# A twelve-sublayer decoder on eight cores: discarded f32r identity products in TensorE's gaps, and the routing exponential as a power on GpSimd

## The edit

All sublayers draw on one f32r identity made at the start (before, the narrow attentions each made their own). A product of 128 x 128 with 512 columns of it, its result never read, is issued n times by `fill`:

```diff
+    def fill(self, pe, bank, n):
+        identr = self.core.identr
+        for _ in range(n):
+            pe.matmul(bank.rearrange("p (c k) -> p c k", c=NT), identr[:], identr[:].unsqueeze(1).to_broadcast([P, NT, P]),
+                      start=True, stop=True)
...
-    def tensor(self, pe, bank, idle=None, warm=WARM):
-        for _ in range(warm):
-            pe.matmul(bank[:, 0:self.nt * P], self.st.core.const("ident"), self.x[:].rearrange("p t d -> p (t d)"), start=True, stop=True)
+    def tensor(self, pe, bank, idle, before=5):
+        self.st.fill(pe, bank, before)
         for t in range(self.nt):
             pe.wait_ge(self.xn_ready, t + 1)
             ins = pe.transpose(bank[:, t * P:(t + 1) * P], self.st.core.xn[:, t, :], self.st.core.const("ident"))
+            if t < self.nt - 1:
+                self.st.fill(pe, idle, 1)
         ins.then_inc(self.turned, 1)
-        if idle is not None:
-            pe.matmul(idle[:, 0:WARM_N], ...)
+        self.st.fill(pe, idle, 3)
```

Narrow attentions (sublayers 0, 1, 7, 9, 10); the cross ones have `before=2`:

```diff
                         stack_product(pe, ps_p[:, j, 0:SCE], j, 1, high_k, low_k).then_inc(k_stacked, 1)
+                    st.fill(pe, ps_s[:, 1, :], 2)
                     pe.wait_ge(norm.xnT_ready, 1)
                     pe.matmul(ps_s[:, 0, 0:NQ], st.piece("wq"), norm.xnT[:], start=True, stop=True).then_inc(q_made, 1)
+                    st.fill(pe, ps_s[:, 1, :], 6)
                     pe.wait_ge(ku_kept, 1)
...
                 turn_sums(NSTACK - 1)
+                st.fill(pe, ps_p[:, 0, :], 3)
...
                 ins.then_inc(o_turned, 1)
+                st.fill(pe, ps_p[:, 0, :], 3)
                 pe.wait_ge(oT_ready, 1)
...
                 ins.then_inc(out_made, 1)
+                st.fill(pe, ps_p[:, 0, :], 4)
```

The FAVOR attention has 4 after its projections, 2 after each of the last two tiles and 2 more, 3 after the last transposes and 4 at its end. The wide cross attention has `before=8`. The talking attention, in front of each `mix` of its last three units (24 of 64 groups):

```diff
+    TALK_FILL, TALK_FILL_FROM = 4, (NUNIT - 3) * NG
...
                         made = ps_m[:, g % 2, 0:w]
+                        st.fill(pe, ps_m[:, g % 2, :], TALK_FILL if g >= TALK_FILL_FROM else 0)
                         pe.matmul(made, st.piece("pre"), S1[:, g % 2, 0:w], start=True, stop=False)
```

The feed-forwards have 3 in front of the first wait for `x_low` and 4 at their end. In the two gated ones the exponential becomes e to a power on GpSimd, VectorE's routing is cut in two and moved behind the products of experts 0 and 1, and the Silu table is brought at the start:

```diff
 # gpsimd, in the loop over experts
+                    if gated and e == NSPLIT - 1:
+                        pool.wait_ge(lx_ready, 1)
+                        pool.tensor_tensor(e_x[:], core.const("euler").unsqueeze(2).to_broadcast([P, NT, E]), e_x[:],
+                                           ALU.pow).then_inc(ex_ready, 1)
 # scalar
-                if routing in ("given", "argmax"):
-                    st.bring_table(act, ACT.Gelu)
+                st.bring_table(act, ACT.Silu if gated else ACT.Gelu)
...
-                if routing in ("softmax2", "top2softmax"):
-                    act.wait_ge(lx_ready, 1)
-                    act.activation(e_x[:], e_x[:], ACT.Exp).then_inc(ex_ready, 1)
 # vector
+                    if gated and e == 0:
+                        route_first()
+                    if gated and e == 1:
+                        route_rest()
                     if e >= 1:
                         accumulate(e - 1)
```

More of the change, by code:

```diff
@@ L37 @@
 FIRST_SEM = 200
-WARM = 1
-WARM_N = 128
 def columns(*pieces):
@@ L49, in columns @@
     return out, at
-CONST, NCONST = columns(("ident", P), ("head8", NH), ("head64", NH), ("expert_no", E), ("minus_half", NT), ("minus_one", 2), ("later", 8), ("own", SHARE), ("stack_of", 4), ("shift_row", 4), ("row_of", 4), ("spread", 4 * P))
+CONST, NCONST = columns(("ident", P), ("head8", NH), ("head64", NH), ("expert_no", E), ("minus_half", NT), ("euler", 1), ("minus_one", 2), ("later", 8), ("own", SHARE), ("stack_of", 4), ("shift_row", 4), ("row_of", 4), ("spread", 4 * P))
 STACK, ROLES, SHIFT_ROW = 4, 4, 24
@@ L240, in tensor @@
             ins = pe.transpose(bank[:, t * P:(t + 1) * P], self.st.core.xn[:, t, :], self.st.core.const("ident"))
+            if t < self.nt - 1:
+                self.st.fill(pe, idle, 1)
         ins.then_inc(self.turned, 1)
-        if idle is not None:
-            pe.matmul(idle[:, 0:WARM_N], self.st.core.const("ident"), self.x[:, 0:WARM_N // D, :].rearrange("p t d -> p (t d)"),
-                      start=True, stop=True)
+        self.st.fill(pe, idle, 3)
     def scalar(self, act, bank, gamma=None, beta=None):
@@ L330, in narrow_attention @@
         addT_high, addT_low = (st.sb(n, [P, NT, NQ], F32R) for n in ("addT_high", "addT_low")) if prior else (None, None)
-        identr = st.sb("identr", [P, P], F32R)
+        identr = core.identr
         causal, causalT = (st.sb(n, [P, P], F32R) for n in ("causalr", "causalTr")) if rope else (None, None)
@@ L451, in _ @@
                     values()
-                    norm.tensor(pe, ps_m, ps_p[:, 3, :])
+                    norm.tensor(pe, ps_m[:], ps_p[:, 3, :], before=2)
                     pe.wait_ge(spread_kept, NSTACK)
@@ L463, in _ @@
                 else:
-                    norm.tensor(pe, ps_m, ps_p[:, 0, :])
+                    norm.tensor(pe, ps_m[:], ps_p[:, 0, :])
                     st.arrive(pe)
@@ L517, in score @@
                         if u < EACH:
-                            pe.wait_ge(masks_kept, 2)
+                            pe.wait_ge(masks_kept, 1)
                         pe.matmul(bank, mine, KS[:, j, x].rearrange("p g k -> p (g k)"), start=True, stop=False)
@@ L557, in scores_T @@
                         else:
-                            pe.wait_ge(masks_kept, 3 if rope else 1)
+                            if rope:
+                                pe.wait_ge(masks_kept, 2)
                         if prior:
@@ L667, in _ @@
                 st.bring_table(act, ACT.Exp)
-                act.activation(identr[:], ident, ACT.Copy).then_inc(masks_kept, 1)
                 for j in range(NSTACK):
@@ L1043, in _ @@
                 pe.wait_ge(k_kept, -(-NJ // K_BANK))
-                norm.tensor(pe, ps_t[:, 0, :], ps_o[:, 1, :], warm=0 if wide else WARM)
+                norm.tensor(pe, ps_t[:, 0, :], ps_o[:, 1, :], before=8 if wide else 2)
                 pe.wait_ge(v_kept, NV)
@@ L1342, in _ @@
                 st.arrive(pe)
-                norm.tensor(pe, ps_r, ps_y[:, 1, :])
+                norm.tensor(pe, ps_r[:], ps_y[:, 1, :])
                 def route():
@@ L1371, in up @@
                         if i == 0:
+                            if g == 0:
+                                st.fill(pe, ps_y[:, 1, :], 3)
                             pe.wait_ge(x_low_ready, 1)
@@ L1418, in _ @@
                             down(e - 1, range(NT * k // NK, NT * (k + 1) // NK))
+                st.fill(pe, ps_g[:, 1, :], 4)
             @block.scalar
             def _(act):
-                if routing in ("given", "argmax"):
-                    st.bring_table(act, ACT.Gelu)
+                st.bring_table(act, ACT.Silu if gated else ACT.Gelu)
                 st.arrive(act)
@@ L1484, in _, with read_logits @@
                     chain.done(dve.memset(logit[:, :, E:15], -BIG))
+                def read_logits():
                     dve.wait_ge(routed, 1)
@@ L1488, in _ @@
                     chain.wait()
[L1490 to L1522, removed]
+                def exponents():
+                    chain.done(dve.tensor_reduce(small[:, 0, :], logit[:, :, 0:E], AX, ALU.max))
+                    chain.wait()
+                    chain.done(dve.tensor_tensor(e_x[:], logit[:, :, 0:E], small[:, 0, :].unsqueeze(2).to_broadcast([P, NT, E]), ALU.subtract))
+                    chain.wait()
+                    dve.tensor_scalar(e_x[:], e_x[:], -100.0, None, ALU.max).then_inc(lx_ready, 1)
@@ new lines, in softmax, with choose @@
+                def softmax(into):
+                    dve.wait_ge(ex_ready, 1)
+                    chain.done(dve.tensor_reduce(small[:, 1, :], e_x[:], AX, ALU.add))
+                    chain.wait()
+                    chain.done(dve.reciprocal(small[:, 2, :], small[:, 1, :]))
+                    chain.wait()
+                    chain.done(dve.tensor_tensor(into, e_x[:], small[:, 2, :].unsqueeze(2).to_broadcast([P, NT, E]), ALU.mult))
+                    chain.wait()
+                def choose():
+                    for t in range(NT):
+                        chain.done(dve.max(top[:, t, :], logit[:, t, 0:E]))
+                    chain.wait()
+                    chain.done(dve.memset(top[:, :, picks:8], -BIG))
+                    chain.wait()
+                    for t in range(NT):
+                        chain.done(dve.match_replace(hit[:, t, 0:15], top[:, t, :], logit[:, t, :], BIG))
+                    chain.wait()
+                    chain.done(dve.tensor_scalar(hit[:, :, 0:E], hit[:, :, 0:E], BIG, None, ALU.is_ge))
+                    chain.wait()
@@ L1523, in _, with route_first @@
+                def route_first():
+                    read_logits()
+                    if routing == "top2softmax":
                         choose()
@@ L1529, in _, with route_rest @@
                         chain.wait()
-                        e_src = lambda: logit[:, :, 0:E]
```

(36 more changed lines are left out.)

## The program it belongs to

```python
x = x + L0_attn(ln(x))        # 0  rope attention, 16 heads of 8, causal
x = x + L0_xattn(ln(x), ctx)  # 1  cross attention on 77 context rows
x = x + L0_ffn(ln(x))         # 2  8 experts, softmax routing, top 2, gated (SiLU)
x = x + L1_attn(ln(x))        # 3  FAVOR+ attention
x = x + L1_xattn(ln(x), ctx)  # 4  cross attention, 16 heads of 64
x = x + L1_ffn(ln(x))         # 5  8 experts, given routing, GELU
x = x + L2_attn(ln(x))        # 6  talking heads, 64 memory keys, top 64 of each row
x = x + L2_xattn(ln(x), ctx)  # 7  cross attention as in 1
x = x + L2_ffn(ln(x))         # 8  8 experts, argmax routing, GELU
x = x + L3_attn(ln(x))        # 9  attention with a Gaussian prior
x = x + L3_xattn(ln(x), ctx)  # 10 cross attention
x = x + L3_ffn(ln(x))         # 11 8 experts + 1 shared, top 2 then softmax, gated (SiLU)
```

## Where the time went without the edit

| | us |
|---|---|
| median of three runs | 1110.51 (1107.97 to 1111.3) |
| the profiled execution's own time | 1109.9 |
| its span on the slowest core (core 7) | 1108.1 |
| PE busy | 936.4 (85%) |
| DVE busy | 649.9 (59%) |
| ACT busy | 445.3 (40%) |
| POOL busy | 331.2 (30%) |

### One profiled run, no edit

One profiled execution on the slowest core, in us unless ns is written; L12 is line 12 of the kernel. 1 busy time (PEld: TensorE's weight loads), 2 busy tenths in 40 slices (PEclk: granted clock), 3 DMA queues, 4 the chain that ended last, 5 costly groups with the idle time before them and its releaser, 6 DMA issues. The chain is left out here.

```text
span 1108.1 us, 16252 instructions; the slowest of 8 cores (1083.1 to 1108.1 us)
## 1 busy us (share of the span) xinstructions
PE 936.4 (85%) x5168; PEld 709.7 (64%) x5168; DVE 649.9 (59%) x2485; ACT 445.3 (40%) x1032; POOL 331.2 (30%) x564
## 2 busy tenths in 40 slices
PE   6997888889899887788686969898997889889777
PEld 2664467458779665566575757776775468667547
DVE  3633245437331189999999999999522221353224
ACT  3652432323144355444333434444322434454324
POOL 2003031320030126345445554555433021110213
PEclk9995679879879898896898978898567769889658
DMA  3003000130020000000000000000003010000300
GB/s 72 1 1 114 1 22 22 56 152 1 1 110 1 10 1 1 1 1 1 1 2 1 1 1 1 1 2 1 1 1 155 1 48 1 10 1 1 129 1 5
DMA packets 2677, 25.85 MB, mean 23 GB/s; under 512 B 545, under 2 KB 673, under 8 KB 1698
## 3 DMA queue, kind: packets, MB, share of 16 engines
q1 hardware_dynamic: 2594, 24.82, 6.1%
HBM read 24.69 MB, written 0.13 MB: 22 GB/s over the span
## 5 line engine op out<-in xcount | busy, mean ns | idle before, releaser
L2421 DVE MAX8 top<-arena_even 128x8 f32<-128x192 f32 (+30 forms) x473 | 162.5, 383 | 0.0
L2426 DVE MATCH_REPLACE8 arena_even<-top,arena_even 128x264 f32<-128x264 f32 (+46 forms) x409 | 152.7, 379 | 0.0
L230 POOL TENSOR_TENSOR ln_rstd<-ln_var,consts 128x2 f32<-128x2 f32 x24 | 16.4, 699 | 395.1 <-DVE ln_var L188 360.9
L2199 PE MATMUL ps_c<-arena_odd 128*128 128x128 f32 (+1 forms) x448 | 86.9, 330 | 19.1 <-ACT AT L2336 11.6
L2199 PEld LDWEIGHTS ps_c<-arena_odd 128*128 128x128 f32 (+1 forms) x448 | 60.8, 191 | 34.9 <-issue 16.9
L740 ACT ACTIVATE PT<-ps_p 128x1024 f32<-128x1024 f32 (+5 forms) x72 | 58.5, 833 | 49.7 <-PE ps_p L574 20.2
L2316 ACT ACTIVATE arena_odd<-Dk,nb 128x264 f32<-128x264 f32 (+31 forms) x64 | 36.2, 566 | 97.5 <-POOL Dk L2121 97.3
L1546 DVE SCALAR_TENSOR_TENSOR X<-ps_y,cw,X 128x128 f32<-128x128 f32 x90 | 25.4, 343 | 83.6 <-PE ps_y L1384 83.6
L2119 POOL TENSOR_SCALAR Dk<-Dt,kth 128x520 f32<-128x520 f32 (+24 forms) x25 | 49.3, 1974 | 71.4 <-DVE kth L2437 71.4
L2128 POOL TENSOR_TENSOR rden<-den,consts 128x1 f32<-128x1 f32 x64 | 35.7, 558 | 94.2 <-ACT arena_odd L2316 76.4
L2177 PE MATMUL ps_m<-arena_even 128*128 128x264 f32 (+55 forms) x112 | 49.8, 533 | 13.9 <-ACT arena_even L2290 13.9
(11 more groups left out here) (402 smaller groups left out, 2253.5 us busy)
## 6 DMA issues: line engine op xcount, KB each, us to landing
arena_even<-w_dram SPq DMA_DIRECT2D x1, 4180.0 KB, 13.7
arena_odd<-w_dram SPq DMA_DIRECT2D x1, 4100.0 KB, 13.7
arena_odd<-w_dram SPq DMA_DIRECT2D x1, 3460.0 KB, 11.5
arena_even<-w_dram SPq DMA_DIRECT2D x1, 3076.0 KB, 12.5
arena_even<-w_dram SPq DMA_DIRECT2D x1, 2944.0 KB, 10.3
arena_even<-w_dram SPq DMA_DIRECT2D x1, 2057.5 KB, 8.1
arena_odd<-w_dram SPq DMA_DIRECT2D x1, 1281.5 KB, 5.5
arena_even<-w_dram SPq DMA_DIRECT2D x1, 768.0 KB, 8.6
```

The lines of the kernel that those rows point to most:

```text
L2199: ins = pe.matmul(ps_c[0:r, n % 2, x * P:(x + 1) * P], A[:, g % 4, cols], post[:, g % 4, :], start=True, stop=True)
L2421: dve.max(eight(g, r, half), source(g, r, half)).then_inc(step[g % 2], 1)
L2426: dve.match_replace(source(g, 1, half), eight(g, r, half), source(g, r, half), -BIG).then_inc(step[g % 2], 1)
```

## Timing with the edit

Run time went down by 1.5%.

The changed kernel takes 0.9851 of the time before (95% interval 0.9825 to 0.9877), which is 1094 us where the kernel before has 1110.5. The plain medians of 20 runs each lie closer, at 1110.83 and 1111.96 us, because they hold runs in which some cores were slowed; the ratio leaves these out, keeps only three of the changed kernel's twenty, and whether the change itself makes such runs more frequent was not tried. On the chip of the last two experiments, called the second chip here, the same kernel took 0.9734 (0.969 to 0.9778), 1079 us against 1108.83. The forecast of 1062 us, 1030 to 1092, had the direction right and the size wrong.

What follows compares the result with a forecast made beforehand. TensorE, often at 1.2 GHz instead of 2.4, was taken to bound most of the kernel outside the talking attention's top-k part. 1110.5 - 64 (clock) + 20 (fillers) - 8 (routing) = 1058, given as 1062 us for the slowest core, range 1030 to 1092.

Steps and rivals of the forecast that it cites:

- Time at the low clock falls from 363 to about 180 us: TensorE on core 7: about 350 fillers, mostly in existing waits, cut its time at 1.2 GHz from 363 to about 180 us.
- Each us at the low clock costs 0.35 us of time, so 64 us are won: Whole kernel: the slope between cores 7 and 1, 0.35 us per us at low clock, makes the clock gain 64 us.
- The fillers cost 20 us on TensorE's path: Talking attention's 96 fillers, up to 20 us, partly on TensorE's path, with some overshoot elsewhere: 20 us given back.
- The exponential on GpSimd gives 8 us: Two gated feed-forwards: the routing exponential leaves ScalarE, ending a wait and table load before the first Silu; about 4 us each.
- The slowest of eight counts for 4 us: Whole launch: the terms sum to 1058 us, but 1062 is forecast because the slowest core of eight counts.

Runs made afterwards that it cites:

- the last two experiments: Changed kernel with only sublayer 0's opening put back (a float32 product for 11 fillers), 0.9837 of the time before; and the changed kernel as it is, 0.9734.

## Afterwards

### Why the forecast had the side right and the size wrong

The change made the kernel 1.5% faster (ratio 0.9851, 0.9825 to 0.9877), 2.7% on a second chip (0.9734, 0.969 to 0.9778), where 4.4% was forecast. The main cause of the gain is TensorE's clock: discarded products of 512 columns in its waits keep it at 2.4 GHz for longer, and on the second chip the time below full clock fell from 341 to 152 us in the mean of the cores. With the new routing alone the kernel took 1.0027 of the time before (0.9978 to 1.0076); with every filler cut to 16 columns the mean granted clock was 0.820 to 0.863, close to the 0.836 to 0.865 of the kernel before, where the changed kernel on the second chip had 0.921 to 0.937, and the time rose to 1.0252 (1.013 to 1.0374) of that before. By the Trainium skill (TensorE: Matmul & The Clock Gate, Part 1: The HAM clock gate) the array is held at 1.2 GHz by default and activity releases it to 2.4. In this the traces agree: 0.921 to 0.937 with the waits filled, 0.836 to 0.865 before. What is missing from the forecast lies, as far as the runs show, in what the fillers themselves cost TensorE, about 35 us where 20 were forecast, and in the routing, which cost 2 us where 8 were to be won. Low clock below means a granted clock of 0.50, 1.2 GHz.

Point by point:

- **Time at the low clock falls from 363 to about 180 us.** Right. In the profile of the second chip it is 134 to 178 us, mean 152, against 341 in the mean before; in that of the first measurement it is 234, 65 of them at 0.81 and not at 0.50.
- **Each us at the low clock costs 0.35 us of time, so 64 us are won.** Not refuted, though it came from two cores of the kernel before alone, 71 us of low clock and 25 us of time apart. Cores of one kernel that differ in the clock of one stage show about the same price in other stages: before, 62.6 us with 58 at the low clock and 50.8 with 20 in the last groups of the talking attention (0.31), 51.4 with 35 and 45.1 with 17 in sublayer 7 (0.35); with the change on the second chip, 52.9 with 31 and 45.0 with 10 in sublayer 1 (0.39), 36.2 with 21 and 32.7 with 10 in sublayer 10 (0.34). Where VectorE was busy all the time it was free: the first 40 of the talking attention's 64 groups take 304 us; with the talking attention's fillers taken out one core had 170 us of them below full clock, most at 0.81, in place of 74, and took 303 us. But the change removed only 6 of its 189 us there (74 to 68). The other 183 at 0.35 are again 64 us, an estimate.
- **The fillers cost 20 us on TensorE's path.** This step failed: the term was too small. On the second chip the mean core gained 27.3 us, and with the 2.2 us that the routing cost the fillers brought 29.5 net, where 64 - 20 = 44 was forecast; if the clock gave 64, they cost about 35. About 20 us of that can be read. The 96 in the talking attention cost at least 6.8 us (96.6 us with them at a clock of 1.00, 89.8 on a core without them), and about 11 as that core still had 12 us at the low clock. In the wide cross attention (sublayer 4) eight fillers stand in front of transposes whose input was ready 5.5 us after the start of the sublayer, and the queries start at 11.0 us in place of 8.5, 2.5 us later. In sublayer 10 six fillers stand in front of split queries that are ready: the first product on them starts at 11.8 us in place of 9.7, with 9 us at the low clock in both; the sublayer lost 19 us at the low clock and only 1.7 us of time. Sublayer 1 took 47.6 us without fillers and 51.7 with them on two cores that both had 27 us at the low clock.
- **The exponential on GpSimd gives 8 us.** This step failed as well, and its sign with it: the cost is 2.2 us. ScalarE's wait of 5.94 us and the table load of 1.28 us are gone from in front of the first Silu, but no price was put on the power, and it is large: 5.4 us for 128 x 32 elements and 2.9 us for 128 x 16, where ScalarE took 0.22 us. VectorE waits for it between experts and TensorE stands 3.5 us. Sublayer 2 became 3.2 us longer, sublayer 11 1.0 us shorter.
- **The slowest of eight counts for 4 us.** Too little. Before, six of eight cores took the same 473.7 us for the talking attention and the slowest core was 8 us above the mean of 1099.9. The fillers move most cores to 458 us, but not all: one core that falls back to 475 us sets the launch. In one run, of 1095.7 us, seven cores took 1067.0 to 1073.6 us and the eighth 1093.8. The mean core of that run, at 1072.3 us, has the same 27 us of gain as on the second chip; the launch kept 15. Over all twenty launches of each kernel the medians are 1110.83 and 1111.96 us, 0.1% apart.

The sum, for the second chip, mean core: 64 from the clock, less 35 for the fillers and 2 for the routing, is 27, where the forecast had 64 - 20 + 8 = 52. The 27 and the 2 are measured, the 64 is an estimate from differences between cores, and the 35 is what is left over, of which 20 can be read.

What stays open: how the 35 us divide between fillers in front of work that was ready and low clock that lay in waits and so had cost less than 0.35; why the clock falls on single cores at the end of the talking attention in spite of the fillers, and what sets off the stretches at 0.81.

### What to carry to other kernels

Price a low clock stage by stage, by what ends last there: where another engine is busy all the time it costs nothing, and a difference between two cores prices only the stages in which they differ. A filler pays only in a wait that is real at full clock; in front of work whose input has arrived it is a cost of its own length, and hundreds of them add up. Read that cost on cores of both kernels with the same time at the low clock in the same stage, where the gain by the clock does not hide it. An operation moved off a busy engine must be priced on the engine that takes it, and by who waits for it in program order; and in a launch timed by its slowest core, a remedy is worth what it brings the core that it helps least.

### What the runs showed that had not been expected

- The granted clock had a third value beside 0.50 and 1.00: 0.81, for most of stretches of about 160 us, on cores 0, 1, 4 and 5 in one profile of the changed kernel, on six cores with the fillers alone and on four without the talking attention's fillers, from 18.3 to 20.8 us on. TensorE was busy 28.6 of 30 us in it. In the changed kernel sublayers 0 and 1 took 148 to 150 us on these cores and 134.7 to 140.4 on the others. None of the 24 cores profiled with the kernel before, the routing alone or the 16-column fillers had it there, and none of the 16 on the second chip. Fillers are not needed for it: with the routing alone cores 6 and 7 had 122 us of it between 908 and 1044 us, and their sublayer 8 took 76.7 and 76.8 us where the other six took 67.9 to 68.1. The Trainium skill (TensorE: Matmul & The Clock Gate, Seeing it yourself) tells of a peak-current limiter that takes a whole die to 13/16 of the clock, 0.81, once three of its cores run dense products. The value agrees, and with the fillers alone all four cores of one die had it, with a pair of the other; in the changed kernel's profile it took cores 0 and 1 of one die and 4 and 5 of the other and left the other two of each at 1.00, and the measurement decides.
- Being busy did not keep the clock up: with fillers of 16 columns TensorE was recorded busy for 96% of a stretch of 57.9 us at a granted clock of 0.75, and 98% of the next 71.1 us at 0.54.
- A power of e with 32 elements in each partition took GpSimd 5.4 us, with 16 elements 2.9 us, and the power -0.5 of 2 elements 0.70 us.
